# Pair products of a DLRM tower, one sample per column tile of TensorE, on one Trainium2 core

**Profiler page.** One profiled execution on the slowest core, in us unless ns is written; L12 is line 12 of the kernel. 1 busy time (PEld: TensorE's weight loads), 2 busy tenths in 40 slices (PEclk: granted clock), 3 DMA queues, 4 the chain that ended last, 5 costly groups with the idle time before them and its releaser, 6 DMA issues.

```text
span 426.2 us, 8387 instructions
## 1 busy us (share of the span) xinstructions
PE 360.5 (85%) x3058; PEld 344.0 (81%) x3058; DVE 216.5 (51%) x649; ACT 191.4 (45%) x425; POOL 284.6 (67%) x299
## 2 busy tenths in 40 slices
PE   0663567979999999989999999899799999898446
PEld 0653567979999998979998999889798999797345
DVE  4575257773567365635667356616565547311011
ACT  2344252445444544455544544454444553465313
POOL 6777775777777767777677767776767767770200
PEclk9887598999999999999999999999999999999959
DMA  7878543343444445344444435334444433331100
GB/s 169 191 220 215 164 96 84 95 114 96 100 110 104 104 103 92 100 119 106 87 98 113 106 89 117 102 87 102 94 100 107 113 85 96 93 84 40 39 12 0
DMA packets 36010, 44.21 MB, mean 104 GB/s; under 512 B 18678, under 2 KB 28367, under 8 KB 35970
## 3 DMA queue, kind: packets, MB, share of 16 engines
q0 software_dynamic: 9440, 19.01, 21.2%
q1 hardware_dynamic: 26375, 24.63, 21.1%
q10 hardware_dynamic: 155, 0.05, 0.1%
HBM read 38.10 MB, written 5.55 MB: 102 GB/s over the span
## 4 chain that ended last, share of the span: by engine, by line
PE 52%; DMA 15%; SPq 14%; ACT 7%; issue 5%; DVE 3%; POOL 3%; ACTq 1%; POOLq 0%; DVEq 0%
PE look_ps L499 21%; PE gram_ps L515 20%; SPq L364 9%; DMA products<-gram 5%; DMA ids_b<-in_ids_t 5%; SPq L343 4%; PE turn_ps L483 3%; POOL rows L465 3%; DMA dense_x<-in_dense_t 2%; PE shared_ps L523 2%; DVE masks L725 2%; PE shared_ps L525 2%; PE shared_ps L524 2%; DMA rows<-in_tbl,idx 2%; DMA pairs<-products 2%
## 5 line engine op out<-in xcount | busy, mean ns | idle before, releaser
L465 POOL DMA_INDIRECT rows<-in_tbl,idx x286 | 280.2, 980 | 102.1 <-issue 79.4
L725 DVE TENSOR_SCALAR masks<-ids_b,row_no 125x256 fp32r<-125x256 int32 x570 | 175.0, 373 | 80.8 <-PE look_ps L499 58.0
L499 PE MATMUL look_ps<-masks,table_hi 125*128 125x256 f32 x570 | 154.5, 304 | 24.6 <-DVE masks L725 9.9
L499 PE MATMUL look_ps<-masks,table_lo 125*128 125x256 f32 x570 | 145.7, 288 | 0.0
L499 PEld LDWEIGHTS look_ps<-masks,table_hi 125*128 125x128 f32 x570 | 112.1, 197 | 29.8 <-issue 21.8
L499 PEld LDWEIGHTS look_ps<-masks,table_lo 125*128 125x128 f32 x570 | 112.4, 197 | 0.0
L515 PE MATMUL gram_ps<-xt 128*104 128x104 f32 x1024 | 102.4, 258 | 9.3 <-ACT xt L612 9.3
L515 PEld LDWEIGHTS gram_ps<-xt 128*104 128x104 f32 x1024 | 99.4, 174 | 13.1 <-ACT xt L612 13.1
L634 ACT COPY gram<-gram_ps 104x832 f32<-104x832 f32 x64 | 54.6, 853 | 69.5 <-PE gram_ps L515 65.9
L483 PE MATMUL turn_ps<-ident,rows 128*128 128x128 f32 x286 | 46.3, 279 | 16.8 <-ACT xt L612 10.4
L612 ACT COPY xt<-turn_ps 128x512 f32<-128x512 f32 (+2 forms) x82 | 43.8, 535 | 36.2 <-PE turn_ps L483 35.3
(11 more groups left out here) (37 smaller groups left out, 186.5 us busy)
## 6 DMA issues: line engine op xcount, KB each, us to landing
ids_b<-in_ids_t SPq DMA_DIRECT2D x65, 125.0 KB
products<-gram SPq DMA_DIRECT2D x62, 84.5 KB
rows<-in_tbl,idx POOLq DMA_INDIRECT x286
xt<-in_tbl SPq DMA_DIRECT2D x4, 560.0 KB
stage<-in_tbl SPq DMA_DIRECT2D x3, 448.0 KB
dense_x<-in_dense_t SPq DMA_DIRECT2D x8, 128.0 KB
gram<-in_tbl SPq DMA_DIRECT2D x2, 448.0 KB
stage<-in_w1z SPq DMA_DIRECT2D x1, 768.0 KB, 6.2
```

What stands on the lines that cost most here:

```text
L465: pool.indirect_dma_start(rows[:, m % RING, k, :], None, tables[f], bass.IndirectOffsetOnAxis(ap=idx[:, t, f:f + 1], axis=0),).then_inc(s_ ...
L499: last = nc.tensor.matmul(look_ps[:, 0:HS], (table_hi, table_lo)[part][:, table_at[f] + e * PART[f] + k, :], masks[:, e, k, :], start=firs ...
L725: last = nc.vector.tensor_scalar(masks[:, e, k, :], ids_b[:, v % IDS, :], row_no[:, row_kind[LOOKED[f]], at:at + 1], None, ALU.is_equal)
```

**Starting point.**

| what | value |
|---|---|
| median of 3 runs | 432.01 us (431.56 to 434.28) |
| the profiled execution | 427.99 us, its span 426.2 us |
| TensorE matmul (PE) busy | 360.5 us, 85% of the span |
| GpSimd (POOL) busy | 284.6 us, 67% |
| VectorE (DVE) busy | 216.5 us, 51% |
| ScalarE (ACT) busy | 191.4 us, 45% |
| mean granted TensorE clock | 0.956 of full speed |
| moved by DMA | 44.21 MB in 36010 packets |

**Reference program.**

```python
e = jnp.stack([tbl_0[ids[:, 0]], ..., tbl_25[ids[:, 25]]], axis=1)      # 2048 x 26 x 128
combined = jnp.concatenate([e, r_dense_x[:, None, :]], axis=1)          # 2048 x 27 x 128
interact = jnp.einsum('bfd,bgd->bfg', combined, combined)
z = interact[:, _TRIU_I, _TRIU_J]                                       # 351 pairs
h = jnp.concatenate([z, r_dense_x], axis=1)
h = jnp.maximum(h @ W_top1 + b_top1, 0.0)                               # 479 -> 512
h = jnp.maximum(h @ W_top2 + b_top2, 0.0)                               # 512 -> 256
y = h @ W_top3
```

**Change tried.** Each sample becomes a matmul of its own, 26 by 26, whose output lies in partitions 32q to 32q+25 for the sample q of its group; the four of a group differ in the column tile. A round fills 208 columns of PSUM, each of a tile's four rounds has a place of its own there, and the copy to `gram` is 128 by 208. `gram` holds two tiles and goes to the scratch in one transfer a tile, all 128 partitions; the six unused partitions of each 32 are zeroed once in PSUM. The landing room of the first two tables is no longer `gram`. In the first half, table loads, ids, table splits, turns and the split of the weights are put in another order.

```diff
@@ -40,7 +40,8 @@
 GROUPS = P // Q
 ROUND = 8
 ROUNDS = GROUPS // ROUND
-COLS = Q * NF
+
+APART = 32
 PAIRS = NV * (NV - 1) // 2
 KZ = 3
 K1 = KZ + 1
@@ -70,8 +71,8 @@
 ROOM_OF = {7: 5, 8: 6}
 BEFORE_WEIGHTS = 4
 
-UPPER_AT = {(0, 0): [2], (1, 0): [3], (1, 1): [4], (2, 0): [5], (3, 0): [6], (3, 1): [7], (4, 1): [8]}
-LOWER_AT = {(0, 0): [1], (1, 0): [2], (1, 1): [3], (2, 1): [4], (3, 0): [5], (4, 0): [6, 7, 8]}
+UPPER_AT = {0: [2], 1: [3], 2: [4], 3: [5, 6], 4: [7]}
+LOWER_AT = {(0, 0): [1], (1, 0): [2], (2, 0): [3], (3, 0): [4], (3, 1): [5, 6], (4, 1): [7, 8]}
 
 
 
@@ -93,7 +94,7 @@
 BANDS = list(range(NF, 0, -KZ))
 LAST_SP, LAST_POOL, LAST_ACT = BANDS[0::3], BANDS[1::3], BANDS[2::3]
 GET_AFTER, GET_STEP = 4, 3
-ASIDE_SP, ASIDE_POOL = (0, 1), (2, 3)
+ASIDE, ASIDE_SP, ASIDE_POOL = [(0, P)], [(0, P // 2)], [(P // 2, P)]
 
 L20 = N1
 L30 = L20 + N2
@@ -126,12 +127,14 @@
 
 def first_steps():
 
+    turns = iter(range(len(FIRST_BATCHES)))
     for n in range(FIRST):
         yield "L", n, 0
-        if n == FIRST - 1:
-            yield "T", 0, n
         yield "L", n, 1
-        yield "T", 0, n + n // (FIRST - 1)
+        if n != 2:
+            yield "T", 0, next(turns)
+    for b in turns:
+        yield "T", 0, b
 
 
 def half_steps(h):
@@ -195,8 +198,11 @@
         rows = sb("rows", [P, RING, DEEP, D])
 
         xt = sb("xt", [P, SLOTS, GROUPS, NV, Q])
-        gram = sb("gram", [P, COLS, GROUPS])
-        products = nc.dram_tensor("products", (2, NF, Q, NF, GROUPS), F32, kind="Internal").ap()
+        with ExitStack() as start:
+            early = sb("early", [P, 2 * PARTS * 2 * D], F32, start)
+        gram = sb("gram", [P, 2, NF, GROUPS])
+        sb("rest_of_early", [P, 2 * PARTS * 2 * D - 2 * NF * GROUPS])
+        products = nc.dram_tensor("products", (2, P, NF, GROUPS), F32, kind="Internal").ap()
         whole = sb("whole", [P, 2, HS])
         h2 = whole
         y_row = whole[0:1, 1, :]
@@ -225,7 +231,6 @@
             stage = sb("stage", [P, (2 * K1 + 2 * N1) * HS], F32, start)
         late = xt[:, SLOTS - 1, :, :, :].rearrange("p g f q -> p (g f q)")
         room = PARTS * 2 * D
-        early = gram[:, :, :].rearrange("p c g -> p (c g)")
         arriving = [x[0:LP, i * room:(i + 1) * room] for x, i in
                     ((early, 0), (early, 1), (stage, 0), (stage, 1), (stage, 2), (late, 0), (late, 1), (late, 0), (late, 1))]
         w1z_in = stage[:, 0:KZ * H1].rearrange("p (c n) -> p c n", c=KZ)
@@ -239,7 +244,7 @@
 
         turn_ps = psum("turn_ps", [P, DEEP * P])
         look_ps = psum("look_ps", [P, 2 * HS])
-        gram_ps = psum("gram_ps", [P, 2, ROUND, P])
+        gram_ps = psum("gram_ps", [P, ROUNDS, 4 * P])
         shared_ps = psum("shared_ps", [P, 2, 2 * HS])
 
         s_idx = [sem(f"s_idx{i}") for i in range(3)]
@@ -263,6 +268,7 @@
         s_zero = sem("s_zero")
         s_ident = sem("s_ident")
         s_no_pairs = sem("s_no_pairs")
+        s_no_gram = sem("s_no_gram")
         s_turned = sem("s_turned")
         s_xt = sem("s_xt")
         s_look = sem("s_look")
@@ -337,18 +343,17 @@
                 eng.wait_ge(s_pairs[t % HALF], t // HALF * (16 * len(BANDS)))
             eng.sem_inc(s_load_open, 1)
 
-        def put_aside(eng, t, qs, done):
-
-            for q in qs:
-                eng.dma_start(products[t % 2, :, q, :, :],
-                              gram[q:COLS:Q, q * NF:(q + 1) * NF, :]).then_inc(done, 16)
+        def put_aside(eng, t, halves, done):
+
+            for lo, hi in halves:
+                eng.dma_start(products[t % 2, lo:hi, :, :], gram[lo:hi, t % 2, :, :]).then_inc(done, 16)
 
         def open_pairs(eng, t):
 
             if t < TILES - 1:
-                eng.wait_ge(s_aside, (t + 1) * (16 * Q))
+                eng.wait_ge(s_aside, (t + 1) * (16 * len(ASIDE)))
             else:
-                eng.wait_ge(s_aside, t * (16 * Q) + 16 * len(ASIDE_SP))
+                eng.wait_ge(s_aside, t * (16 * len(ASIDE)) + 16 * len(ASIDE_SP))
                 eng.wait_ge(s_aside_pool, 16 * len(ASIDE_POOL))
             if t < 2:
                 eng.wait_ge(s_no_pairs, 1)
@@ -359,10 +364,11 @@
         def lay_out_pairs(eng, t, tops, done):
 
             at = t % HALF * Q
+            by_row = products.rearrange("t (q i) j g -> t i q j g", q=Q)
             for top in tops:
                 z, n = PLACE[top][1], min(KZ, top)
                 eng.dma_start(pairs[z:z + top, at:at + Q, KZ - n:KZ, :],
-                              products[t % 2, 0:top, :, top - n:top, :]).then_inc(done, 16)
+                              by_row[t % 2, 0:top, :, top - n:top, :]).then_inc(done, 16)
 
         def store_scores(sp, h):
 
@@ -384,20 +390,19 @@
                                  tables[f].rearrange("(p k) d -> p (k d)", p=LP)[p0:p1, :]).then_inc(s_table[i], 16)
 
             load_idx(sp, 0)
-            for i in range(NL):
-                if i < IDS:
-                    load_ids(sp, i)
-                elif i < FIRST:
+            for i in range(IDS):
+                load_ids(sp, i)
+                load_table(i)
+            load_dense(sp, 0)
+            load_idx(sp, 1)
+            for i in range(IDS, FIRST):
+                next_ids(sp, i)
+                load_table(i)
+            for i in range(FIRST, NL):
+                load_table(i)
+                if i < FIRST + IDS:
                     next_ids(sp, i)
-                elif i == FIRST + 2:
-                    next_ids(sp, FIRST)
-                load_table(i)
-                if i == IDS:
-                    load_idx(sp, 1)
             load_idx(sp, 2)
-            for v in range(FIRST + 1, FIRST + IDS):
-                next_ids(sp, v)
-            load_dense(sp, 0)
             sp.wait_ge(s_table_lo, BEFORE_WEIGHTS + 1)
             sp.sem_inc(s_load_open, 1)
             sp.dma_start(w1z_in, w1z).then_inc(s_weights, 16)
@@ -423,7 +428,7 @@
                     next_ids(sp, n + IDS)
                 elif kind == "G" and i == ROUNDS - 1 and n < TILES - 1:
                     open_aside(sp, n)
-                    put_aside(sp, n, range(Q), s_aside)
+                    put_aside(sp, n, ASIDE, s_aside)
                     assert waiting is None
                     waiting = n, GET_AFTER, BANDS
                 elif kind == "G" and i == ROUNDS - 1:
@@ -508,13 +513,15 @@
                     pe.wait_ge(s_xt, batch_no(t + 1, 0))
                     pe.wait_ge(s_look_taken, looks_of(t // HALF)[-1] + 1)
                 n = t * ROUNDS + r
-                if n >= 2:
-                    pe.wait_ge(s_gram_taken, n - 1)
+                if n == 0:
+                    pe.wait_ge(s_no_gram, 1)
+                if n >= ROUNDS:
+                    pe.wait_ge(s_gram_taken, n - ROUNDS + 1)
                 for j in range(ROUND):
-                    four = xt[:, t % SLOTS, r * ROUND + j, :, :]
-                    last = nc.tensor.matmul(gram_ps[0:COLS, n % 2, j, 0:COLS],
-                                            four[:, 0:NF, :].rearrange("p f q -> p (f q)"),
-                                            four[:, 1:NV, :].rearrange("p f q -> p (f q)"), start=True, stop=True)
+                    for q in range(Q):
+                        one = xt[:, t % SLOTS, r * ROUND + j, :, q]
+                        last = nc.tensor.matmul(gram_ps[q * APART:q * APART + NF, r, j * NF:(j + 1) * NF],
+                                                one[:, 0:NF], one[:, 1:NV], start=True, stop=True)
                 last.then_inc(s_gram, 1)
 
             def split_products(out, weights, values, start, stop):
@@ -625,14 +632,14 @@
 
             def take_round(t, r):
 
-                if r == 0 and t > 0:
-                    act.wait_ge(s_aside, t * (16 * Q))
+                if r == 0 and t > 1:
+                    act.wait_ge(s_aside, (t - 1) * (16 * len(ASIDE)))
                 elif r == 0:
                     act.wait_ge(s_table_lo, 2)
                 n = t * ROUNDS + r
                 act.wait_ge(s_gram, n + 1)
-                nc.scalar.copy(gram[0:COLS, :, r * ROUND:(r + 1) * ROUND].rearrange("p (q j) g -> p q j g", q=Q),
-                               gram_ps[0:COLS, n % 2, :, 0:COLS].rearrange("p g (j q) -> p q j g", q=Q)).then_inc(s_gram_taken, 1)
+                nc.scalar.copy(gram[:, t % 2, :, r * ROUND:(r + 1) * ROUND],
+                               gram_ps[:, r, 0:ROUND * NF].rearrange("p (g j) -> p j g", j=NF)).then_inc(s_gram_taken, 1)
 
             def upper_part(h, t):
 
@@ -683,12 +690,14 @@
                 elif kind == "L":
                     if i == 1:
                         take_lookup(n)
-                        if n == FIRST:
+                        for j in UPPER_AT.get(n, []):
+                            upper_table(j)
+                        if n == FIRST + 1:
                             upper_weights()
-                    for j in UPPER_AT.get((n, i), []):
-                        upper_table(j)
                 elif kind == "G":
                     take_round(n, i)
```

(16 more changed lines are left out.)

**Effect.** The edit saved 5.9% of the run time.

The changed kernel takes 407.23 us (median of 4 runs, 404.46 to 408.62) against 431.82 us before: ratio 0.941, interval 0.935 to 0.946. The profiled execution took 407.33 us, its span is 405.5 us. Medians and ranges here count every run; the ratios leave out runs over 1.5% above the fastest of the same kernel.

The account below looks back on a forecast made before the run. TensorE was taken to bound the kernel until the gathers end, then, once faster, the gathers. Waits of 20.5 us plus 3.5 us behind the last gather, less some 3 us, made 21 us: 432 to 411 us, range 400 to 440.

Parts of the forecast that it names:

- The tiles work side by side: TensorE's products: the four column tiles multiply in parallel rather than one after another, held likelier at about 2 in 3.
- One after another, a record costs at least 24 ns: TensorE's products, if tiles take turns: a 26-column record costs at least a quarter of 96 ns, 4096 again 98 us.
- side by side, even two at a time, 49 us go: TensorE's products: with even two column tiles working in parallel, 49 us of about 98 us go.
- The stated worst case: Tiles work in turn at 29 ns a record: TensorE gains 20 us, kernel 444 us; slower by over 1%: chance 0.22.
- TensorE's gain reaches the end for 20.5 us at most: Middle of the kernel: a faster TensorE removes at most GpSimd's 20.5 us of waits for its turns, then gathers bound.
- 17.5 had been put in: Middle of the kernel: GpSimd's 20.5 us of waits for turns, less some 3 us of gathers that still wait.
- The products of the last tile lose about 3 us: Behind the last gather: the last tile's products, 6.13 us, get about 3 us shorter.
- The copy behind them: Behind the last tile's products: their copy, a quarter of the elements a partition, loses about 0.5 of 0.86 us.
- 3.5 had been put in: Behind the last gather: about 3 us from the last tile's products plus about 0.5 us from their copy.
- The reordered start counts as nothing sure: First half of the kernel: the new order was given no sure gain in the sum.
- Three of four issues to the scratch are mostly off the path: Transfers to the scratch: three of four issues a tile go, 0.81 us each, mostly without effect on the time.

**Why the prediction held in total, and which of its terms did not.**

The prediction was 411 us, in a range of 400 to 440, and the change took 407.23 us, ratio 0.941 (0.935 to 0.946) to the kernel before.

The main cause: the four samples of a group are multiplied side by side in four column tiles. One record of 26 columns costs 52 ns when all four samples share one column tile, 27 ns with two tiles, 16 ns with four; with one tile the whole kernel took 535.92 us. The four short records that take the place of one of 92 ns (1.47 us / 16) cost 64 ns. What the shorter products give stops at the gathers: with half of the products left out the kernel still took 404.80 us.

- The tiles work side by side, at about 2 in 3: they did. The Trainium skill, TensorEngine Tiling (Array Packing), Key Properties, has different tiles load weights and multiply in parallel; the trace agrees, by the 52, 27 and 16 ns above.
- One after another, a record costs at least 24 ns, a quarter of 96; side by side, even two at a time, 49 us go: this step failed. A record of a quarter of the columns isn't a quarter of the cost: alone in one tile it took 52 ns. By the 27 ns measured with half of the products, two tiles would have cost an estimated 4096 x 27 ns = 111 us, more than the 98 us before; of one, two and four tiles only four gain, and it was 33 us of busy time (102.4 to 69.1). The stated worst case, 29 ns a record and 444 us, was far too mild: it was 52 ns and 536 us. The total didn't suffer, because it counted on no more than GpSimd's 20.5 us of waits: 33 us of shorter products were enough for that as 49 would have been.
- TensorE's gain reaches the end for 20.5 us at most, then the gathers bound the kernel: right that the gathers bound it, not in the sizes. GpSimd's waits for turns fell from 20.5 to 3.7 us, 16.8 us less, where 17.5 had been put in, but its issue gaps grew from 79.4 to 83.2 us, and the last gather starts 15.1 us earlier (383.0 to 367.9). A gain that had been left out came to it: from the start of the last gather to the last tile's products it was 8.6 us before and 4.6 after, since TensorE lagged less. With half of the products left out the last tile's products began at 372.7 us, as with all of them (372.5), while TensorE's waits for rows rose from 3.1 to 23.2 us. But the bound was nearly met from TensorE's own side. Between the second and the last tile's products its busy time in products fell by 27.8 us (88.4 to 60.6), and the stretch by 13.9 us. Some of the rest went into lookups behind a round (1.37 us in place of 1.22) and some into stops within the products (11.3 us over the run). A sum over that stretch comes near: 28 rounds between lookups save 0.26 us each, and seven tiles of four rounds in a row save 0.8 us each (6.04 us before, 5.23 with one stop after), 13 us. Such a tile before (start us, us, what), and one after (start us, us, engine, records, idle before):

```profile
187.80 6.04 PE gram_ps L515 x64
```

```profile
89.73 2.63 PE L523 MATMUL gram_ps<-xt 128*26 128x26 f32 x164 [0.86 <-ACT xt L619]
93.50 1.47 PE L523 MATMUL gram_ps<-xt 128*26 128x26 f32 x92 [1.14 <-issue]
```

- The products of the last tile lose about 3 us: wrong. They took 6.6 us in place of 6.1, because TensorE stopped in them twice, for 0.93 and 1.54 us. The copy behind them lost 0.5 us, as said. With about 1 us less from that copy to the network's first step and 0.6 us less in the network, all behind the start of the last tile's products gave 1.6 us, where 3.5 had been put in.
- The reordered start counts as nothing sure: too low, by the times. On the kernel before, the new start alone gave a ratio of 0.984 (0.977 to 0.991); with the start put back, the changed kernel took 411.99 us (ratio 0.950, 0.942 to 0.958, which overlaps the change's). Its path isn't shown: with the start alone the last gather started at 382.8 us, as in the kernel before (383.0).
- Three of four issues to the scratch are mostly off the path: right in the main. With four transfers a tile put back, the kernel took 1.8 us more than the changed kernel beside it (409.69 and 407.88 us), with overlapping intervals. ScalarE's copies lost 33 us of busy time (54.6 to 21.3), and none of TensorE's waits in the trace before is put down to them. No run keeps the wide copies with the new products, so what ScalarE's relief adds isn't told apart; with all samples in one column tile the narrow copies alone didn't help.

So the total was in part luck. In the traces 15.1 us up to the last gather, 4.0 from there to the last tile's products and 1.6 behind, 20.7 in sum, stand for the 17.5, nothing and 3.5 us of the prediction, 21 in sum. The medians differ by 24.6 us; the 3.9 us between stay open, as the profiled execution before was that much shorter than its kernel's median.

**What to carry to other kernels.**

Price a short matmul by a trace of a short matmul, not by its share of a long one's columns: here a quarter of the columns in one column tile cost over half (52 of 92 ns), and of one, two and four column tiles only four side by side beat the wide matmul that threw three quarters of its output away. Before counting what a faster engine saves, add up the busy time and issue gaps of the engine that feeds it: its waits for the fast engine, and the time by which the fast engine trails its last piece of work, are the most that can be gained (here 20.5 and 8.6 us, of which 15.1 and 4.0 were gained). Look for stops in long runs of very short matmuls: here the rounds with a lookup between each two had none in their products, while four rounds in a row stopped for 0.3 to 3.0 us at a time.

**What the runs showed of the hardware.**

Runs of short matmuls stop at set places of the program. In the changed kernel's last tile, 128 records lie between the stops of 0.93 and 1.54 us. The first tile's 256 records show the same places in three executions (start us, us, engine, records, idle before): the changed kernel, the changed kernel run again, and the kernel with half of the products, two column tiles in use.

```profile
42.14 4.01 PE L523 MATMUL gram_ps<-xt 128*26 128x26 f32 x245 [0.85 <-ACT xt L619]
48.20 0.41 PE L523 MATMUL gram_ps<-xt 128*26 128x26 f32 x11 [2.04 <-issue]
```

```profile
41.50 1.92 PE L523 MATMUL gram_ps<-xt 128*26 128x26 f32 x117 [0.86 <-ACT xt L619]
46.41 2.06 PE L523 MATMUL gram_ps<-xt 128*26 128x26 f32 x128 [3.00 <-issue]
49.87 0.41 PE L523 MATMUL gram_ps<-xt 128*26 128x26 f32 x11 [1.40 <-issue]
```

```profile
41.60 3.18 PE L523 MATMUL gram_ps<-xt 128*26 128x26 f32 x117 [0.86 <-ACT xt L619]
46.81 0.49 PE L523 MATMUL gram_ps<-xt 128*26 128x26 f32 x11 [2.03 <-issue]
```

The stops come after 117 or 245 records, 128 apart, but not each time at both. The DMA queue of instructions (packets, MB, share of 16 engines), before and after, with half of the products, and with one column tile:

```profile
q8 instruction: 24, 0.39, 0.4%
```

```profile
q8 instruction: 48, 0.79, 0.8%
```

```profile
q8 instruction: 32, 0.52, 0.6%
```

```profile
q8 instruction: 48, 0.79, 0.6%
```

A packet is 0.79 MB / 48 = 16 KB. The changed kernel has 24 packets more than the kernel before for 3072 records more, and 16 more than with half of the products for 2048 records more: 128 records, with their weight loads, a packet. Two packets fall into the last tile, where no other transfer runs. With one column tile the packets are as many, but a record takes 52 ns, and TensorE's products show no such stop. With half of the products, at 27 ns, they show one, the 2.03 us in the first tile above, a stretch in which the DMA engines were 67% busy or more; the last tile of that run shows none. So the stops point to instructions being fetched more slowly than 16 ns a record with its weight load uses them up; no run here changed the fetch itself. The Trainium skill, Runtime: NRT & Kernel Launch, Instruction fetch mechanics, has instructions refilled in blocks of 16 KiB, 256 instructions, at a cost that is mostly hidden. The trace agrees on the block, 128 records with 128 weight loads; on the cost it differs in part, with 11.3 us of stops within the products in one run of the changed kernel and 12.5 in another.

The granted clock didn't show in what a short record costs. In the changed kernel's last tile 98 records took 1.56 us at a granted clock of 1.00 (2.4 GHz), and after a stop of 0.93 us the next 128 took 1.92 us at 0.50 (1.2 GHz), 16 and 15 ns each. In the kernel before, the first tile's wide records took 177 ns each at 0.50 (22 in 3.9 us, after 7.98 us of idle time) and 91 ns at 1.00 (44 in 4.0 us).

The lookup that follows a round of 26-column records took 1.37 to 1.39 us for ten records in place of 1.22 us, with one column tile in use, with two and with four. What makes it longer, no run took apart.
